# Loading two neighbouring column blocks of the adjacency matrix with one transfer

### What is the reference?

```python
def _layernorm(x, axis=-1, eps=1e-05):
    m = jnp.mean(x, axis=axis, keepdims=True)
    v = jnp.var(x, axis=axis, keepdims=True)
    return (x - m) / jnp.sqrt(v + eps)
...
    def _L0_gnn_ref(x, L_tilde, weights, bias):
...
        T_prev = x
        out = T_prev @ weights[0]
        T_curr = L_tilde @ x
        out = out + T_curr @ weights[1]
        for k in range(2, K + 1):
            T_next = 2.0 * (L_tilde @ T_curr) - T_prev
            out = out + T_next @ weights[k]
            T_prev, T_curr = (T_curr, T_next)
        return out + bias

    def _L1_gnn_ref(t, x, A):
...
        Ax = A @ x
        outer = R_CONST * jnp.sum(x * Ax, axis=1, keepdims=True)
        return F_CONST - B_CONST * x - outer
    x = _layernorm(x + _L0_gnn_ref(x, adj, L0_gnn_weights, L0_gnn_bias), axis=-1)
    x = _layernorm(x + _L1_gnn_ref(L1_gnn_t, x, adj), axis=-1)
    return x
```

### What does the change do?

The matrix is stored so that the blocks of one row of blocks stand side by side in each partition: 16 blocks of 8 KB, one after the other. A block alone is now 128 pieces of 8 KB that lie 128 KB apart. Where two loads that follow each other are of the same row and of neighbouring columns, and two neighbouring slots are free in the plan, they become one transfer of 16 KB a partition (2 MB), whose completion both blocks wait for (`told` names the semaphore). The blocks of sweep 2, the `y` blocks and the two halves of `x` are loaded alone as before.

```diff
--- before.py
+++ after.py
@@ -47,10 +47,18 @@
     kind: str
     number: int = 0
     slot: int = 0
+
+    told: int = 0
     landed: int = 0
-
-    frees: object = None
     last_use: tuple = ()
+
+
+@dataclass
+class Load:
+
+
+    blocks: list
+    frees: list
 
 
 @dataclass
@@ -280,16 +288,34 @@
         use(b)
 
 
+
     free_at = [(-1.0, i) for i in range(SLOTS)]
     last_in, uses = [None] * SLOTS, [0] * SLOTS
-    for b, begins in loads:
+    single = {id(b) for row in p.up for b in row.items}
+
+    def load(blocks, slots):
+
+        p.loads.append(Load(blocks, [last_in[i] for i in slots if last_in[i]]))
+        uses[slots[0]] += 1
+        for b, i in zip(blocks, slots):
+            b.slot, b.told, b.landed = i, slots[0], 16 * uses[slots[0]]
+            free_at[i], last_in[i] = (ends[id(b)], i), b
+
+    n = 0
+    while n < len(loads):
+        b, begins = loads[n]
+        twin = loads[n + 1][0] if n + 1 < len(loads) else b
+        by_two = (twin.r == b.r and abs(twin.c - b.c) == 1 and not {"y", "x"} & {b.kind, twin.kind}
+                  and not {id(b), id(twin)} & single)
+        at, i = min((max(free_at[i][0], free_at[i + 1][0]), i) for i in range(SLOTS - 1))
+        if by_two and at <= begins:
+            load(sorted((b, twin), key=lambda e: e.c), (i, i + 1))
+            n += 2
+            continue
         at, i = min(free_at)
         assert at <= begins
-        b.slot, b.frees = i, last_in[i]
-        uses[i] += 1
-        b.landed = 16 * uses[i]
-        free_at[i], last_in[i] = (ends[id(b)], i), b
-        p.loads.append(b)
+        load([b], (i,))
+        n += 1
 
 
     n_gather = n_side = n_turn = 0
@@ -452,14 +478,16 @@
 
         @block.sync
         def _(sp):
-            for b in p.loads:
-                if b.frees:
-                    sp.wait_ge(*freed(b.frees))
+            for load in p.loads:
+                for b in load.frees:
+                    sp.wait_ge(*freed(b))
+                b, n = load.blocks[0], len(load.blocks)
                 if b.kind == "x":
-                    sp.dma_start(a_ring[:, b.slot, :], x_halves[b.c]).then_inc(s_slot[b.slot], 16)
+                    sp.dma_start(a_ring[:, b.slot, :], x_halves[b.c]).then_inc(s_slot[b.told], 16)
                 else:
-                    sp.dma_start(a_ring[:, b.slot, :], a_blocks[b.r, b.c].rearrange("p t i -> p (t i)")
-                                 ).then_inc(s_slot[b.slot], 16)
+                    sp.dma_start(a_ring[:, b.slot:b.slot + n, :].rearrange("p s i -> p (s i)"),
+                                 a_blocks[b.r, :, b.c:b.c + n].rearrange("p c t i -> p (c t i)")
+                                 ).then_inc(s_slot[b.told], 16)
             sp.wait_ge(s_out, 16 * len(p.groups))
 
         @block.scalar
@@ -472,7 +500,7 @@
             def round_half(b, g):
                 n = 2 * b.number + g
                 if g == 0:
-                    act.wait_ge(s_slot[b.slot], b.landed)
+                    act.wait_ge(s_slot[b.told], b.landed)
                 if n >= HALVES:
                     act.wait_ge(s_split, n - HALVES + 1)
                 part = slice(g * half * wide, (g + 1) * half * wide)
@@ -674,7 +702,7 @@
             def multiply_pair(b):
 
                 for one in (b.low, b.high):
-                    pe.wait_ge(s_slot[one.slot], one.landed)
+                    pe.wait_ge(s_slot[one.told], one.landed)
                     once(s_y, "y", one.c + 1)
                 for t in range(tiles):
                     for one, part in ((b.low, low), (b.high, high)):
@@ -691,7 +719,7 @@
                 elif b.kind == "pair":
                     multiply_pair(b)
                 else:
-                    pe.wait_ge(s_slot[b.slot], b.landed)
+                    pe.wait_ge(s_slot[b.told], b.landed)
                     if row.sweep == DOWN:
                         once(s_x_act, "p3", p.x_order.index(b.c) + 1)
                     first = not any(e.kind in ("plain", "diagonal") for e in row.items[:k])
@@ -769,7 +797,7 @@
                     pe.wait_ge(s_x_act, n - 1)
                     pe.wait_ge(s_x_dve, n - 1)
                 once(s_ready, "ready", 3)
-                pe.wait_ge(s_slot[block.slot], block.landed)
+                pe.wait_ge(s_slot[block.told], block.landed)
                 for t in range(tiles):
                     at = r % 4 * wide + t * P
                     last = nc.tensor.matmul(x_bank(n)[:, t, :], a_ring[part, block.slot, at:at + P],
@@ -1034,7 +1062,7 @@
     adj, x = np.asarray(adj), np.asarray(x)
 
     a_blocks = np.ascontiguousarray(
-        adj.reshape(nb, wide, nb, tiles, P).transpose(0, 2, 4, 3, 1))
+        adj.reshape(nb, wide, nb, tiles, P).transpose(0, 4, 2, 3, 1))
 
     x_halves = np.ascontiguousarray(x.T.reshape(feat, 2, 2, n // 4).transpose(1, 2, 0, 3).reshape(2, P, n // 4))
     arrays = {"a_blocks": a_blocks, "x_halves": x_halves,
```

### What did one profiled run look like?

The page is one execution under the profiler, slowest core; times in us unless marked ns, Lnnn a source line. Parts: engine busy times, 40 slices in busy tenths (PEclk is TensorE's granted clock), DMA queues, the critical chain, the costliest instruction groups (busy, mean ns, idle before and its releaser), DMA issues.

```text
span 1704.5 us, 18658 instructions
## 1 busy us (share of the span) xinstructions
PE 1642.5 (96%) x7396; PEld 1037.2 (61%) x7396; DVE 1052.2 (62%) x1124; ACT 825.6 (48%) x893; POOL 110.4 (6%) x133
## 2 busy tenths in 40 slices
PE   7999999999999999899999999999999999999985
PEld 4444445556667778688888884556555665577332
DVE  1122334455677888798989884467666675677155
ACT  1112223344566676677777772344445454456010
POOL 0100000001111110000000001010000000000000
PEclk9999999999999999999999999999999999999999
DMA  9999999999999999799999998999999999999996
GB/s 385 378 422 421 421 421 421 421 421 421 421 420 410 387 386 358 291 365 362 375 376 372 380 387 311 422 399 393 406 421 420 421 421 421 420 421 421 421 422 263
DMA packets 94726, 674.57 MB, mean 396 GB/s; under 512 B 10544, under 2 KB 12720, under 8 KB 12720
## 3 DMA queue, kind: packets, MB, share of 16 engines
q1 hardware_dynamic: 92160, 671.13, 96.5%
q10 hardware_dynamic: 2480, 2.26, 0.4%
HBM read 671.25 MB, written 2.10 MB: 395 GB/s over the span
## 4 chain that ended last, share of the span: by engine, by line
PE 84%; DMA 11%; DVE 3%; ACT 1%; issue 0%; DVEq 0%; SPq 0%; ACTq 0%
PE acc L656 18%; PE acc L660 18%; PE acc L658 18%; PE acc L668 12%; DMA a_ring<-a_blocks 11%; PE spare L681 6%; PE side L668 3%; PE side L681 2%; PE spare L775 2%; DVE a_low L847 2%; PE turned L730 1%; PE turned L681 1%; ACT a_high L479 1%; PE turned L760 1%; DMA w_all<-weights 0%; PE acc L681 0%
## 5 line engine op out<-in xcount | busy, mean ns | idle before, releaser
L847 DVE TENSOR_TENSOR a_low<-a_ring,a_high 128x1024 fp32r<-128x1024 f32 x708 | 857.2, 1244 | 271.8 <-ACT a_high L479 255.7
L479 ACT ACTIVATE a_high<-a_ring 128x1024 fp32r<-128x1024 f32 x708 | 734.0, 1057 | 385.6 <-DMA a_ring<-a_blocks 203.0
L656 PE MATMUL acc<-a_high,operand 128*128 128x512 f32 x1416 | 566.9, 400 | 19.1 <-DVE a_low L847 17.0
L660 PE MATMUL acc<-a_high,operand 128*128 128x512 f32 x1416 | 554.8, 392 | 0.0
L658 PE MATMUL acc<-a_low,operand 128*128 128x512 f32 x1416 | 554.8, 392 | 0.0
L656 PEld LDWEIGHTS acc<-a_high,operand 128*128 128x128 f32 x1416 | 267.5, 189 | 111.6 <-DVE a_low L847 44.2
L668 PE MATMUL side<-a_ring,raw 128*64 128x512 f32 x696 | 312.4, 602 | 0.0
L660 PEld LDWEIGHTS acc<-a_high,operand 128*128 128x128 f32 x1416 | 267.4, 189 | 58.1
L668 PE MATMUL acc<-a_ring,raw 128*64 128x512 f32 x640 | 299.5, 602 | 1.3 <-DMA a_ring<-a_blocks 1.3
L658 PEld LDWEIGHTS acc<-a_low,operand 128*128 128x128 f32 x1416 | 267.8, 189 | 52.2
L668 PEld LDWEIGHTS acc<-a_ring,raw 128*64 128x64 f32 x640 | 80.9, 137 | 137.6 <-issue 129.1
(11 more groups left out here) (77 smaller groups left out, 635.0 us busy)
## 6 DMA issues: line engine op xcount, KB each, us to landing
a_ring<-a_blocks SPq DMA_DIRECT2D x638, 1024.0 KB, 11.9
a_ring<-x_halves SPq DMA_DIRECT2D x2, 1024.0 KB, 10.7
out<-total ACTq DMA_DIRECT2D x8, 256.0 KB, 9.5
w_all<-weights ACTq DMA_DIRECT2D x2, 64.0 KB, 6.5
bias_all<-bias ACTq DMA_DIRECT2D x1, 32.0 KB, 10.6
```

What stands on the lines that cost most here:

```text
L479: act.activation(a_high[:, n % HALVES, :], a_ring[:, b.slot, part], ACT.Copy).then_inc(s_high, 1)
L656: nc.tensor.matmul(acc[:, place, :], rounded, a_high[:, n % HALVES, part], start=first and t == 0, stop=False, skip_group_check=True)
L660: last = nc.tensor.matmul(acc[:, place, :], rest, a_high[:, n % HALVES, part], start=False, stop=False, skip_group_check=True)
L847: nc.vector.tensor_tensor(a_low[:, n % HALVES, :], a_ring[:, b.slot, part], a_high[:, n % HALVES, :], ALU.subtract).then_inc(s_low, 1)
```

### What were the times without the change?

| | |
|---|---|
| time, median of 3 | 1701.02 us (1699.45 to 1702.95) |
| the profiled execution: its time, its span | 1706.29 us, 1704.5 us |
| PE, DVE, ACT busy | 96%, 62%, 48% of the span |
| read from HBM | 671.25 MB, 395 GB/s over the span |
| mean granted TensorE clock | 0.992 |

### What happened to the run time?

New time over old: 1.0116, so slower.

The kernel after takes 1722.57 us (median of 4, 1720.92 to 1724.83) against 1700.89 us before: ratio 1.0116, 95% interval 1.0101 to 1.0131. It is slower by about 20 us. The profiled execution has a span of 1720.6 us.

What follows compares the result with a forecast made beforehand. Transfers were taken to bind two stretches, TensorE sweep 2. Fewer packets gave -5.4 us in sweep 1 and -3.7 us in sweep 3, joint landing and slots +3 us: together -6 us, so 1695 us, range 1686 to 1708.

Steps and rivals of the forecast that it cites:

- Transfers bind two stretches: 100 to 400 and 1200 to 1650 us: transfers bind at 421 GB/s, 2.49 us a block; in sweep 2 TensorE binds, 368 GB/s.
- A packet has a cost of its own: DMA queues: about 9 ns a packet (3 to 16); nine fewer save 85 ns of 4980, 42 ns a block.
- That saves 9 us: Bound stretches: sweep 1, some 140 blocks, over nine tenths double, -5.4 us; sweep 3, about 90 double, -3.7 us.
- A block lands with its neighbour, and two neighbouring slots must be free: Ring of slots: landing up to 2.5 us later where TensorE waits, and needing two free neighbours, costs +3 us.
- Its one figure on the ring: Loads issued 200 to 400 us land after 17.9 us (median), so about seven of nine slots are in flight.
- The strongest way to the other side: Both bound stretches: 8 KB rows 128 KB apart cost 2% of rate, 16 us, giving 1711 us; slower overall had chance 0.24.
- the sign: Whole kernel: faster by over 0.2% at chance 0.52, within 0.2% at 0.24, slower at 0.24.

### Why was the prediction wrong?

It said 1695 us, 0.35% faster, with 1711 us as the worst case named; the kernel was 1.2% slower (1722.57 against 1700.89 us). The main cause is the two rules that a double load brings into the ring of nine slots: it must wait for two free neighbouring slots, and neither of its blocks may be used before both have landed. Point by point:

- *Transfers bind two stretches, at 421 GB/s, and TensorE binds between them.* Right for sweep 1 and for sweep 2, which did not change (369 against 368 GB/s). For sweep 3 the chain of waits was misread: it does not stay on loads until the end, but goes over none between 1098 and 1590 us, and TensorE was busy 441.88 of the 450 us from 1200 us on. There both were near their limit, so little of a saving on transfers could show; how much was not tested.
- *A packet has a cost of its own of about 9 ns (3 to 16), and the change removes packets.* Right. It removed 24912 of them and 165 us of engine time, 6.6 ns a packet; by the medians, a 16 KB packet took 611 ns where two of 8 KB took 622, 11 ns less. The Trainium skill, page "DMA: Bandwidth & Descriptors", section "Measured", puts the time of a 4 KB transfer issued from GpSimd down to its 64 packets, about 10.5 ns each. That is the time of a whole transfer divided by its packets and not the cost of a packet on one engine, and no run here made such transfers; that the two figures are near each other confirms nothing.
- *That saves 9 us, with over nine tenths of the loads of sweep 1 doubled and about 90 blocks of sweep 3.* The counts were near: 110 of the 118 blocks that landed from 100 to 400 us came in double loads, and 78 of the 201 after 1200 us. Each engine was busy 10 us less than before. But about half of the 9 us reached the end: with everything of the change but the larger transfers the kernel took 1729.05 us, and with them 1724.82 us, 4.2 us less, from four runs each, so the size is rough. Where the engines run dry for want of a slot, a quicker packet only lengthens the idle time; how much of the rest went that way was not measured by itself.
- *A block lands with its neighbour, and two neighbouring slots must be free: +3 us.* This is the step that failed: the term was mis-sized, and it is the main cause. With these two rules alone, and packets of 8 KB as before, the kernel took 1729.05 us against 1703.18 us, 25.9 us more (ratio 1.0148, interval 1.0129 to 1.0168). The wait for two free neighbours alone cost 0.56%, landing together alone 0.30%, both 1.48%. The prediction gave a late landing of up to 2.5 us as its size and did not count slots. Its one figure on the ring, seven of nine in flight between 200 and 400 us, was right (6.9 on average there), but from 20 to 110 us the kernel before had only 3.26 loads in flight, and no slot empty in either stretch. The change left 1.0 to 1.5 slots empty on average and held blocks longer, and as SyncE issues in order, a wait of 10.0 or 11.7 us for two neighbours held up every load behind it, until the DMA engines ran dry: 20 GB/s from 64 to 69 us, 60 GB/s for 3 us at 276.5 us. A diagonal block, which is kept for a second use, blocked its neighbour's slot along with its own. A slot less is not the same loss: with eight slots the kernel before took 0.44% more, and its first three rows ended within 0.1 us of those with nine. By the profiles, 2 to 10 us of the loss of the change are TensorE being busy longer, at a granted clock that was 0.97 to 0.98 where it waited and 0.99 to 1.00 before (1644.3 and 1646.4 us busy after, 1636.5 and 1642.5 us in two executions without the two rules); the rest is waiting.
- *The strongest way to the other side: pieces 128 KB apart cost the memory 2%.* They cost nothing. With the layout alone the kernel took 1703.08 us (ratio 0.9996, interval 0.9984 to 1.0009), at 421 GB/s. The Trainium skill, page "DMA: Bandwidth & Descriptors", section "Latency and other measured facts", lists a power-of-two pitch as a danger: 207 GB/s at 512 KiB against 214 at full rate, in copies within HBM. No run here tried that pitch; at 128 KB there is no loss. So the sign was missed for another reason than the one named.

The two costs together are more than their sum. The account that fits is that they draw on the same reserve. A slot that is empty for want of a neighbour and a slot that is filled but not yet usable both come out of the loads in flight: 6.43 before, 5.6 with either, 4.71 with both. With one of them the rate from 100 to 400 us was 419 or 421 GB/s; with both it was 407. That the shared reserve is the reason is argued from these means and rates and not shown: no run gave the kernel more slots. Nor was the rule for pairing varied. The plan takes a double load even if its two slots come free only when the first block is due (`at <= begins`), while a single load takes the slot that is free first; a stricter rule might keep part of the saving without the long waits.

### What carries over to other kernels?

Before two loads are made into one, count slots, not bytes. Look at the stretches that wait for transfers (sweep 2 here had 2.4 loads in flight and nothing empty, and lost nothing, as TensorE binds it). Go through the plan there and note for each double load how long its first slot stands empty until the second is free, and what waits behind it; then add the joint landing. In this ring of nine slots, some held for a second use, a gain of 11 ns a packet did not pay for that. A run with one slot less, a change of one number, tells what a ring can spare evenly, here 0.44%, but not what such gaps cost (1.48%).

### What did the runs show of the hardware?

- Reading a 1 MB block as 128 pieces of 8 KB, 128 KB apart, ran at the same 421 GB/s as reading it in one piece (1703.08 against 1704.65 us).
- A transfer of 16 KB a partition went out as packets of 16 KB: 22144 of them, median 611 ns, 2% under twice the median of an 8 KB packet (311 ns). In a stretch where the ring kept up, the rate was 425 GB/s where the kernel before has 421 (427 when the kernel after was run again). Busy us of PE, PEld, DVE, ACT, POOL, then clock, DMA share and GB/s, before and after:

```profile
1450.00:1500.00 50.00, 50.00 (x226) 31.32 (x225) 31.51 (x33) 25.13 (x28) 1.53 (x3) 1.00 1.01 421
1450.00:1500.00 50.00, 49.58 (x221) 33.38 (x219) 35.07 (x35) 27.85 (x30) 0.00 (x0) 1.00 1.01 425
```

- Two costs that both take loads in flight from one ring came to more than their sum: 0.56% (waiting for two free slots) and 0.30% (landing together) alone, 1.48% together.
